# Units of 64 rows for four blocks instead of two, in a linear layer whose weights are summed from adapters

### What does this kernel compute?

```python
# x: 32x64x1024 f32; wq: 32 adapters x 1024 x 1024 int32; weight: 1024x1024 f32
dW = jnp.einsum('i,ijk->jk', scale * wscale, wq.astype(f32)) + jnp.dot(scale, wzp.astype(f32))
W = weight + dW
db = jnp.einsum('i,ij->j', scale * bscale, bq.astype(f32)) + jnp.dot(scale, bzp.astype(f32))
b = bias + db
return x + (jnp.einsum('bsi,oi->bso', x, W) + b)
```

### Which lines change?

Blocks 4 to 7 are cut into units of 64 rows, where blocks 6 and 7 were; blocks 0 to 3 stay whole. There are 12 units in place of 10 (LAST is 11), and the weight's rows for blocks 5, 6 and 7 are each loaded during the second unit of the block before.

```diff
-    WHOLE = NB - 2
+    WHOLE = NB - 4
...
-                if i == 8 and (u < WHOLE or u == WHOLE + 1):
+                if i == 8 and (u < WHOLE or (u - WHOLE) % 2 and u < LAST):
 
                     sp.wait_ge(summed, unit_begun[u] + 1)
-                    load_stage(u + 1 if u < WHOLE else NB - 1)
+                    load_stage(u + 1 if u < WHOLE else (u + WHOLE + 1) // 2)
```

### What does the profiler show before the change?

The page is one execution under the profiler, slowest core; times in us unless marked ns, Lnnn a source line. Parts: engine busy times, 40 slices in busy tenths (PEclk is TensorE's granted clock), DMA queues, the critical chain, the costliest instruction groups (busy, mean ns, idle before and its releaser), DMA issues.

```text
span 391.7 us, 3126 instructions
## 1 busy us (share of the span) xinstructions
PE 316.2 (81%) x1180; PEld 171.4 (44%) x1180; DVE 310.5 (79%) x176; ACT 63.4 (16%) x91; POOL 14.6 (4%) x26
## 2 busy tenths in 40 slices
PE   0983000689979997999799988999799999999994
PEld 0862000634465444644374437444644443443431
DVE  0009989998999899998999899989899899999001
ACT  1672000011102110202020112011011121121200
POOL 3000010001000100010000100010000100000000
PEclk9998555579986999599959996899779999999999
DMA  7999999999999999999999999999999999999913
GB/s 261 421 393 420 422 422 421 422 422 418 424 418 425 418 422 422 421 422 420 421 422 422 422 420 423 419 421 417 409 410 410 410 409 410 410 408 417 419 68 107
DMA packets 30736, 155.58 MB, mean 397 GB/s; under 512 B 4961, under 2 KB 7009, under 8 KB 17538
## 3 DMA queue, kind: packets, MB, share of 16 engines
q1 hardware_dynamic: 30016, 154.68, 96.6%
q10 hardware_dynamic: 706, 0.71, 0.5%
HBM read 146.99 MB, written 8.39 MB: 397 GB/s over the span
## 4 chain that ended last, share of the span: by engine, by line
DMA 53%; PE 26%; DVE 14%; SPq 3%; ACT 2%; issue 1%; DVEq 0%
DMA ring<-_itok_Bx4096x_dram 53%; PE acc L386 14%; DVE W L266 14%; PE acc L368 8%; SPq L170 3%; PE turn L349 2%; PE turn L343 2%; PE acc L359 1%; ACT WT L450 1%; ACT yT L455 1%; SPq L181 0%; DVE y L309 0%; DVEq L265 0%; DVEq L252 0%
## 5 line engine op out<-in xcount | busy, mean ns | idle before, releaser
L266 DVE SCALAR_TENSOR_TENSOR W<-ring,coef,W 128x2048 f32<-128x2048 int32 x90 | 211.6, 2352 | 19.8 <-DMA ring<-_itok_Bx4096x_dram 9.9
L368 PE MATMUL acc<-xT,WT 128*128 128x512 f32 x384 | 180.5, 628 | 3.1 <-ACT WT L450 3.1
L368 PEld LDWEIGHTS acc<-xT,WT 128*128 128x128 f32 x384 | 76.1, 203 | 96.1 <-issue 92.4
L343 PE MATMUL turn<-fold,W 128*128 128x64 f32 x192 | 37.1, 383 | 52.2 <-DVE W L266 52.2
L295 DVE SCALAR_TENSOR_TENSOR W<-ring,coef,W 128x1024 f32<-128x1024 int32 x56 | 68.8, 1281 | 2.3 <-DMA ring<-_itok_Bx4096x_dram 1.5
L343 PEld LDWEIGHTS turn<-fold,W 128*128 128x128 f32 x192 | 36.0, 293 | 53.4 <-issue 39.3
L386 PE MATMUL acc<-xT,WT 128*64 128x512 f32 x256 | 55.8, 594 | 1.9 <-ACT WT L450 1.9
L455 ACT ACTIVATE yT<-acc,b_col 128x512 f32<-128x512 f32 x32 | 22.0, 687 | 213.5 <-PE acc L368 161.6
L386 PEld LDWEIGHTS acc<-xT,WT 128*64 128x64 f32 x256 | 18.0, 137 | 36.8 <-issue 34.3
L320 PE MATMUL turn<-ident,y 128*128 128x128 f32 x128 | 18.3, 306 | 12.2 <-DMA y<-in_x_dram 11.1
L450 ACT ACTIVATE WT<-turn,zp_sum 128x1024 f32<-128x1024 f32 (+1 forms) x9 | 8.7, 971 | 91.7 <-PE turn L343 87.9
(11 more groups left out here) (26 smaller groups left out, 25.1 us busy)
## 6 DMA issues: line engine op xcount, KB each, us to landing
ring<-_itok_Bx4096x_dram SPq DMA_DIRECT2D x254, 512.0 KB, 9.4
y<-in_x_dram SPq DMA_DIRECT2D x4, 2048.0 KB, 15.9
out_dram<-y SPq DMA_DIRECT2D x1, 7168.0 KB, 24.0
stage<-in_L_cond_weight_dram SPq DMA_DIRECT2D x7, 512.0 KB, 10.0
ring<-_itok_Bx4096x_dram SPq DMA_DIRECT2D x4, 256.0 KB, 6.9
out_dram<-y SPq DMA_DIRECT2D x2, 512.0 KB, 3.8
stage<-in_L_cond_weight_dram ACTq DMA_DIRECT2D x1, 512.0 KB, 21.6
WT<-in_itok_Bx_dram ACTq DMA_DIRECT2D x1, 128.0 KB
```

Source lines behind the costliest of these rows:

```text
L266: nc.vector.scalar_tensor_tensor(out=part, in0=ring[:, t % RING, :], scalar=coef2[:, i:i + 1], in1=part if i else stage[:, :], op0=ALU.mul ...
L343: mm = nc.tensor.matmul(turn[:, u % 2, at:at + H], W[:, u % 2, j * IN + k * P:j * IN + (k + 1) * P], fold[:, :], start=True, stop=True)
L368: mm = nc.tensor.matmul(acc[:, q, :], WT[:, u % 2, k, :], xT[:, k, q * BANK:(q + 1) * BANK], start=(k == 0), stop=(k == KT - 1))
```

### What were the times without the change?

| | before |
|---|---|
| time, median of 3 runs | 393.21 us (391.93 to 394.79) |
| time of the profiled execution | 393.54 us |
| span of the profiled execution | 391.7 us |
| TensorE matmul busy | 316.2 us (81%) |
| VectorE busy | 310.5 us (79%) |
| ScalarE busy | 63.4 us (16%) |
| moved by DMA | 155.58 MB, mean 397 GB/s |
| VectorE steps of whole blocks, 128x2048 (line 266) | 96 x 2.35 us |
| VectorE steps of units, 128x1024 (line 295) | 56 x 1.28 us |

### Faster or slower?

The edit saved 0.7% of the run time.

The changed kernel takes 390.20 us (median of 18 runs, 389.67 to 393.14) against 393.42 us (18 runs, 391.68 to 395.08) of the kernel before: ratio 0.993, 95% interval 0.9911 to 0.9949. The forecast was 390.8 us, 387.8 to 393.8, with "within 1%" as the likeliest case. The profiled spans differ by about the same: 388.4 against 391.7 us.

A forecast was written before the change was run, and what follows sets the result against it. Stream and sums bound up to the last whole block, then TensorE; with units earlier, last sum at 364.1. Span 388.5 or 391.5 us by where the slow start falls, measured times 1.5 above span; forecast 390.8 us, 387.8 to 393.8.

The forecast's parts named there:

- within 1%: Whole kernel: time changes by no more than 1% either way; chance 0.63, against 0.30 for faster and 0.07 for slower.
- TensorE's lag: From the last whole block on, TensorE sets the end before the change, turning the last unit 7.5 us after its sum.
- TensorE catches up and then has to wait: Before unit 10: TensorE gains 3.2 us per unit, is free near 340.8, and waits for the sum at 343.
- The slow start: After a wait at unit 10 or the last unit, TensorE starts at clock 0.50, costing about 5 us.
- The first branch: Unit 10 starts slow after 2 us wait, takes 23 us; last unit follows without a gap; span about 388.5 us.
- The other branch: The last unit itself starts slow after 3 us: 364.1 + 22.4 + 5 = 391.5 us of span.
- What a slow start costs: On TensorE after 2.6 us of idling: clock 0.50 for about 10 us, costing about 5 us.
- The cost of the stream: Two units take 42.3 us of stream and sums where a block took 41.1; last sum at 364.1, 2.4 us later.
- The way to a slower kernel: 4 KB packets and VectorE's smaller steps make each unit take 22 us; last sum 371, time about 399 us.
- its rule: After 2.6 us of TensorE idling, the granted clock shows 0.50 for about 10 us.

### Why was the prediction right?

**Main cause.** Before, TensorE was the path from the last whole block to the end: it started the first 64-row unit 38 us after the sum of the last whole block, when that unit's sum had been there for 16 us, and still turned the last unit 7.5 us after its sum. Starting the units two blocks earlier gives TensorE eight units instead of four to catch up in, so the last turn now comes 0.6 us after its sum. That takes 6.9 us off. The sums come 3.6 us later: in units, with 4 KB packets, the stream moves 409 GB/s, in whole blocks, with 8 KB packets, 421 GB/s. For the 34.6 MB of two blocks with their weight rows these rates make, as an estimate, 2.4 us; the remaining 1.2 us is about what one wait costs (below). The difference is 3.3 us of span (391.7 to 388.4), and 393.42 to 390.20 us of time. That TensorE's lag was the path is shown by the kernel before with three matmuls, whose results nobody reads, in TensorE's wait ahead of the last whole block's turn: the granted clock stayed at 1.00, TensorE gained 4.05 us there, and the span fell by 4.0 us to 387.7 with the same stream and sums. Its time was 389.27 us, so keeping the clock up at that one place brought as much as cutting two more blocks.

**TensorE catches up and then has to wait.** The prediction took 17.9 us for a unit on TensorE and let it be free for unit 10 at 340.8, where the sum would come at 343. It was free at 341.4 and the sum came at 344.85. The wait was 3.52 us instead of 2.2, so the mechanism was right and the size too small, because the sums were taken as too early (below).

**The slow start lands in unit 10 or in the last.** The prediction named two branches: unit 10 starts slow after its wait and hides the next one (388.5 us of span), or the last unit starts slow itself (391.5). It did not decide between them, and put its likeliest time in the middle. The first branch came: after the 3.52 us the granted clock was 0.50 until about 352, unit 10 took 20.9 us from turn to turn instead of 17.9, and the last unit followed at full clock; span 388.4 us. That this is so close to 388.5 is partly luck: unit 10 was turned 1.9 us later than foreseen (344.9 instead of 343) and took 2.1 us less than foreseen (20.9 instead of 23), and the two errors cancel. The other branch could be made. With matmuls that kept TensorE busy ahead of unit 10 alone, unit 10 ran at full speed, and in the traced execution (391.34 us) the last unit waited 1.84 us and ran at 0.50 for a while; the median of ten was 392.27 us, 2 us slower, with three times near 389.9, two near 391.4 and five near 393.3 us. With both waits filled the span was 388.1 us and the median 390.25 us, no better than the changed kernel without them. So the slow start of unit 10 costs at most 0.6 us of the end: it fits almost wholly into the time that TensorE would have waited for the last sum.

The profiled execution is one case. The times of the changed kernel stand in groups, twelve of eighteen from 389.67 to 390.40 us, five from 391.38 to 391.71 and one at 393.14. So do those of the kernel before: four from 391.68 to 391.93 us, ten from 393.21 to 393.61 and four from 394.79 to 395.08. Only the largest group of each has a trace here, and what the others did is open; with both waits filled the changed kernel's groups were still there (seven, two and one of ten). The Trainium skill, in "TensorE: Matmul & The Clock Gate", section "Part 1: The HAM clock gate", says that the moment at which the clock rises under sustained matmuls varies from run to run. No run here shows that, for each kernel has a trace of one execution only.

**What a slow start costs was taken too large.** The prediction took 5 us. In unit 10 it was 3.0 us (1.2 in the turn, 1.8 in the product), ahead of the last whole block 4.4 us (38.2 us from turn to first unit, 33.8 with the clock kept up). The low clock lasted from about 345.5 to 352 us in unit 10, and some 10 us (278 to 288) in the last whole block before; why it came back sooner isn't known.

**The cost of the stream was undersized.** The prediction took 21.15 us for a unit, the mean of the four before, and 364.1 us for the last sum; measured were 365.33 us, 21.3 us a unit from the last whole sum at 195. Before, the four intervals were 21.9 us (the first behind the whole blocks), 21.75 us (with a weight load) and twice 20.5 us. With eight units the first took 22.0 us, the three with a weight load 21.7 to 21.8 us and three others 20.5 to 20.6 us, but unit 10's, without a weight load, took 21.70 us, with a wait of 1.04 us for a tile. That one interval, 1.2 us longer than its like, accounts for what the prediction missed; why the wait came there isn't known. That the stream and not VectorE's smaller steps makes the sums later was shown by halving the bytes in the units, in a kernel that leaves half of each row out: VectorE's same steps then took 20.42 us a unit, so 40.8 us for two where a whole block takes 41.1 us, and the last sum came 7.0 us earlier, at 358.37.

A window of the core in the units, kernel after, with the rate in its last column:

```profile
core 0: us, PE busy (x) PEld busy (x) DVE busy (x) ACT busy (x) POOL busy (x), PEclk, DMA share, GB/s
...
233.00:300.00 67.00, 63.73 (x336) 27.34 (x336) 64.67 (x55) 12.21 (x20) 1.87 (x2) 1.00 1.03 409
```

In whole blocks the kernel before moved 421 GB/s (from 106 to 147 us). The Trainium skill, in "DMA: Bandwidth & Descriptors", section "Why small descriptors are slow (HBM only)", gives a packet a fixed cost of about 3 cycles beside 32 bytes a cycle; by that, as an estimate, 4 KB packets would be 1.2% slower than 8 KB packets (262 against 259 cycles for 8 KB). The direction agrees; these traces show 2.9%. That the size of the packets alone makes this difference was not tried.

**The way to a slower kernel.** The prediction's strongest way was that every unit takes the 22 us of the first, with the last sum at 371. It did not come: the first took 22.0 us again, the other seven 20.4 to 21.8 us, and the last sum came at 365.33.

**Of two, three and four cut blocks, three was best, where TensorE and the sums meet.** With three blocks in units the kernel took 388.76 us, less than with two (393.42) or four (390.20): TensorE then turned the last unit 1.0 us after its sum, without having waited for a sum in any unit, and one block less was streamed at the lower rate. The fourth block adds stream time (its last sum comes at 365.33 instead of 363.90 us) and the wait ahead of unit 10.

### What carries over to other kernels?

When a consumer lags at the end because it starts on large pieces, work out where its queue catches up with the producer, and begin the small pieces only as early as that: each further one costs the producer (here the last sum came 2.1 us later for the third block cut and 1.4 us for the fourth) and buys nothing. Where a low clock behind a wait lies on the path, a few matmuls put into the wait can bring as much as smaller pieces (here 4.0 us). A wait of the catching-up engine isn't lost time by itself; ask whether the low clock behind it falls where the engine would have waited anyway, or on the last piece, where nothing hides it. A mean over a few pieces right behind a change of mode is too short a sample for the rate of many.

### What had not been expected of the hardware

The clock fell after shorter waits than the 2.6 us from which the prediction had taken its rule. These windows are of the kernel after with TensorE kept busy ahead of unit 10, around unit 9 and around the last unit:

```profile
core 0: us, PE busy (x) PEld busy (x) DVE busy (x) ACT busy (x) POOL busy (x), PEclk, DMA share, GB/s
...
323.00:325.00 2.00, 1.72 (x16) 1.75 (x16) 1.87 (x3) 0.11 (x1) 0.00 (x0) 1.00 1.04 414
325.00:327.00 2.00, 1.22 (x7) 0.47 (x8) 2.00 (x3) 0.69 (x1) 0.00 (x0) 0.63 1.01 406
327.00:329.00 2.00, 2.00 (x8) 0.65 (x6) 2.00 (x3) 0.00 (x0) 0.00 (x0) 0.51 1.04 414
329.00:331.00 2.00, 2.00 (x12) 0.62 (x10) 2.00 (x2) 0.00 (x0) 0.00 (x0) 1.00 1.02 406
...
367.00:369.00 2.00, 2.00 (x7) 0.98 (x9) 0.00 (x0) 0.47 (x1) 0.00 (x0) 0.50 1.04 425
```

Ahead of unit 9 TensorE had waited 0.80 us for the sum and then 0.78 us for ScalarE, and the clock was at its lower level from about 325 to 329 us; unit 9's product took 15.38 us. In the kernel after, the same place had waits of 0.42 and 0.78 us and the clock stayed at 1.00 (13.96 us). With the wait of 1.84 us ahead of the last unit the fall came when TensorE was already at work again, as it had in unit 10 of the kernel after (0.89 from 344 to 346 us), and the last unit's product took 15.10 instead of 13.95 us. In the kernel with three blocks cut, on the other hand, waits of 1.29 us for the sum and 0.76 us for ScalarE ahead of block 3 left the clock at 1.00 (194 to 204 us). So a wait's length did not settle by itself whether, and when, the clock would fall.
